# Graph attention on one core: a reordered prologue and end, and the low halves of v made by VectorE alone

## The chip, the cores and the metric

The kernel runs on one NeuronCore of a Trainium2 chip. Its engines are TensorE (PE in the profile; its weight loads are PEld), VectorE (DVE), ScalarE (ACT), GpSimd (POOL) and SyncE (SP), which here only issues DMAs. The metric is the device time of one execution in microseconds (us). The kernel before took 744.91 us, the median of three runs (742.88 to 745.3).

## The reference

```python
h = jnp.maximum(_layernorm(x, axis=-1), 0.0)      # x: 4096 x 256, fp32, eps 1e-5
q, k, v = h @ Wq.T, h @ Wk.T, h @ Wv.T            # each W: 256 x 256
scores = jnp.where(adj.T, q @ k.T, -1e30)         # 4096 x 4096
attn = jnp.where(adj.T, softmax(scores, axis=1), 0.0)
return x + attn @ v
```

The adjacency matrix is boolean, with about one edge in 256. The kernel gets it transposed, one byte per edge.

## The kernel before

**Numbers in two halves.** Matrix operands are float16 pairs: a high half (the value rounded to float16) and a low half (what is left, again in float16). A product of two such operands takes three matmul passes: high by high, high by low, low by high. ScalarE makes high halves out of PSUM, and VectorE or GpSimd makes low halves as value minus high half. The three parts of a product stand in `G_PASSES`, `S_PASSES` and `V_PASSES`.

**What is computed.** q and k are never made. With `a` = Wq^T Wk (scaled), the kernel makes `g` = a applied to h, and a score is g times h. hT (256 features on 2 x 128 partitions, by 4096 nodes) stays in SBUF as `hT_hi` and `hT_lo`; v stays as `vv` (32 chunks of 128 nodes, 256 high and 256 low columns). 32 tiles of 128 query rows then go through three steps: `scores` (48 matmuls of 512 columns, in four pieces of 1024 keys), mask and softmax, and `weigh` (three passes over 32 chunks of keys, with 2 matmuls each). The probabilities (`p_hi`, `p_lo`) are turned by DMA transposes into `pT` before `weigh` can read them.

**The prologue** works on x in eight groups of 512 nodes (four chunks of 128). For one group g, in the order of its data:

1. VectorE: `group_stats` (four `bn_stats`, four `bn_aggr`), ScalarE: `batch_std` (a square root), VectorE: `batch_rstd`, a chain of six instructions on 4 or 8 columns (reciprocal, one Newton step, and the shift), each of which waits for the one before it.
2. ScalarE: `normalise` (four instructions, in place in `x_in`).
3. TensorE: `turn_x` (eight transposes into `g_ps`), ScalarE: `group_hT_hi` (ReLU out of PSUM), VectorE: `group_hT_lo`.
4. TensorE: the scores of the first two tiles (`EARLY`) against this group's keys (12 matmuls), VectorE: `mask_early`, twice.
5. TensorE: `project_v` (24 matmuls into `acc_ps`, the whole of one PSUM tensor), ScalarE: `v_hi_of`. For groups 0 to 3 ScalarE then copies all of `acc_ps` once more, as float32, into `v_f` (line 516, in the space of `p_lo`), and GpSimd subtracts in SBUF (line 394). For groups 4 to 7 (`LATE_V` on) VectorE subtracts straight from PSUM (line 609). The next `project_v` waits until `acc_ps` is read.

A row of names recurs below. **Round g** is one pass of the loops at lines 542, 782 and 947: TensorE does the scores of group g, turns x of group g + 1, projects v of group g. The batches of `batch_rstd` are groups 0, 1, 2, 3, then 4 with 5 and 6 with 7. GpSimd also turns edges into the bias of the mask (`bias_of`, line 369) for tiles 0 to 3.

**Start and end.** Ahead of the rounds TensorE multiplies the two weights, runs two rows of 10 idle matmuls (`BUSY_BEFORE_WEIGHTS`, `BUSY_BEFORE_G`), turns the first group of x (`turn_x(0)`), and makes the first g in two halves (`project_first_g`), with `turn_wv` (the transposes of Wv) between them. At stage i the steady loop does scores of tile i, then weighs tile i - 1. So at the end TensorE does scores of tile 31, weighs tile 30, and weighs tile 31; the last wait for the transposes of tile 31's probabilities.

**What sets the order.** All of it is written by hand: each engine's program is a list, and semaphores tie them. SyncE issues DMAs in order too.

## Time and profile before

| | before |
|---|---|
| median of the runs | 744.91 us |
| the profiled execution | 745.34 us |
| its span | 743.5 us |
| TensorE busy | 727.1 us (98%) |
| ScalarE busy | 472.9 us (64%) |
| VectorE busy | 286.5 us (39%) |
| GpSimd busy | 283.7 us (38%) |
| mean granted clock | 0.998 |

The profiled execution has 1.84 us outside its span. A row of the timeline gives the start, the busy time, the instruction, how many are merged, and in brackets how long the engine had been idle before it and who ended that. The records of one matmul overlap those of the next, so the time of a stretch of matmuls is read as the difference of two starts.

```profile
PE   8789999999999999999999999999999999999997
PEclk9999999999999999999999999999999999999999
```

Each digit is a fortieth of the span (18.6 us): TensorE is short of full only in the first four slices and the last.

### The profile page before, as it was taken

The page shows a single profiled execution, that of the slowest core. Times are in us where ns is not written, and L with a number is a line of the kernel's source. Part 1 is how long each engine was busy: PE and PEld are TensorE (multiplying, and loading weights), DVE is VectorE, ACT ScalarE, POOL GpSimd, SP SyncE. Part 2 cuts the span into 40 slices and gives each one's busy share as a digit, 9 for nine tenths or more (in the row PEclk, how much of TensorE's full clock was granted, in tenths as well). Part 3 has the DMA queues.
Part 4 walks back from the last instruction along what each step waited for, and adds up shares of the span by engine and source line. Part 5 has one row for each costly group of instructions (what it writes and reads, how often), then busy time and mean ns, then how long its engine had stood idle before and what let it go on. Part 6 is the DMA issues. An engine that isn't in the chain of part 4 may idle for free.

```text
span 743.5 us, 12422 instructions
## 1 busy us (share of the span) xinstructions
PE 727.1 (98%) x4038; PEld 399.5 (54%) x4038; DVE 286.5 (39%) x650; ACT 472.9 (64%) x618; POOL 283.7 (38%) x152
## 2 busy tenths in 40 slices
PE   8789999999999999999999999999999999999997
PEld 7456455555555554555555554555555555555556
DVE  4976614333223334333233333323243333223343
ACT  3665957566776666577765666776665667756642
POOL 1443462234444333344442333444422344443320
PEclk9999999999999999999999999999999999999999
DMA  7220878568764666676664667656665777666656
GB/s 256 70 65 1 140 166 157 128 149 157 142 129 111 137 134 138 141 153 124 139 130 107 138 141 155 141 118 137 135 133 114 154 155 147 112 118 139 107 114 123
DMA packets 289241, 97.61 MB, mean 131 GB/s; under 512 B 272064, under 2 KB 285120, under 8 KB 289216
## 3 DMA queue, kind: packets, MB, share of 16 engines
q1 hardware_dynamic: 288944, 97.03, 62.3%
q8 instruction: 14, 0.23, 0.1%
q10 hardware_dynamic: 272, 0.26, 0.1%
q14 instruction: 11, 0.09, 0.1%
HBM read 25.95 MB, written 4.19 MB: 41 GB/s over the span
## 4 chain that ended last, share of the span: by engine, by line
PE 86%; SPq 1%; DMA 1%; issue 0%; DVE 0%; ACT 0%; DVEq 0%
PE score_ps L862 41%; PE acc_ps L901 28%; PE acc_ps L902 14%; PE g_ps L855 2%; DMA pT<-p_lo 1%; SPq L307 1%; SPq L312 1%; ACT p_hi L485 0%; PE acc_ps L898 0%; PE acc_ps L899 0%; DVE attn_scaled L695 0%; DVE y L700 0%; ACT score L478 0%; DVE exp_bias L653 0%; SPq L223 0%
## 5 line engine op out<-in xcount | busy, mean ns | idle before, releaser
L377 POOL TENSOR_TENSOR p_lo<-score,p_hi 128x1024 f16<-128x1024 f32 x120 | 256.6, 2140 | 378.5 <-ACT p_hi L485 377.8
L901 PE MATMUL acc_ps<-vv,pT 128*128 128x512 f16 x992 | 324.0, 379 | 0.0
L478 ACT ACTIVATE score<-score,exp_bias,a_norm 128x1024 f32<-128x1024 f32 x128 | 157.4, 1230 | 198.9 <-DVE exp_bias L653 196.6
L902 PE MATMUL acc_ps<-vv,pT 128*128 128x256 f16 x1024 | 279.1, 273 | 0.0
L862 PE MATMUL score_ps<-hT_hi,gT_hi 128*128 128x512 f16 x512 | 152.8, 380 | 8.0 <-DVE hT_lo L602 6.7
L901 PEld LDWEIGHTS acc_ps<-vv,pT 128*128 128x128 f16 x992 | 97.1, 98 | 117.0
L627 DVE CUSTOM_DVE_ANT_0 score<-score_ps,edge_bias 128x1024 f32<-128x1024 f32 (+1 forms) x32 | 38.0, 1190 | 310.3 <-PE score_ps L862 173.5
L862 PE MATMUL score_ps<-hT_lo,gT_hi 128*128 128x512 f16 x512 | 153.1, 381 | 0.0
L862 PE MATMUL score_ps<-hT_hi,gT_lo 128*128 128x512 f16 x512 | 152.8, 380 | 0.0
L627 DVE CUSTOM_DVE_ANT_0 score<-score_ps,edge_bias,row_max 128x1024 f32<-128x1024 f32 (+1 forms) x104 | 125.8, 1211 | 62.6 <-PE score_ps L862 50.6
L485 ACT ACTIVATE p_hi<-score 128x1024 f16<-128x1024 f32 x128 | 135.3, 1057 | 10.7 <-ACT score L478 8.2
L497 ACT ACTIVATE edge_bias<-edges,masked_bias 128x1024 bf16<-128x1024 uint8 x112 | 119.1, 1136 | 0.0
L902 PEld LDWEIGHTS acc_ps<-vv,pT 128*128 128x128 f16 x1024 | 100.2, 98 | 14.8
L862 PEld LDWEIGHTS score_ps<-hT_hi,gT_hi 128*128 128x128 f16 x512 | 49.8, 98 | 65.0 <-DVE hT_lo L602 7.8
L862 PEld LDWEIGHTS score_ps<-hT_hi,gT_lo 128*128 128x128 f16 x512 | 50.3, 98 | 61.0 <-issue 1.1
L862 PEld LDWEIGHTS score_ps<-hT_lo,gT_hi 128*128 128x128 f16 x512 | 50.2, 98 | 60.7 <-issue 0.6
L505 ACT ACTIVATE low_part<-acc_ps,inv_sums 128x256 f32<-128x256 f32 x31 | 14.3, 462 | 17.1 <-DVE inv_sums L666 9.9
L478 ACT ACTIVATION_READ_ACCUMULATOR score<-score,exp_bias,a_norm 128x1 f32 x128 | 24.0, 187 | 0.0
L371 POOL TENSOR_SCALAR edge_bias<-edges 128x1024 bf16<-128x1024 uint8 x16 | 16.4, 1048 | 19.1 <-DVE row_max L627 10.5
L672 DVE SCALAR_TENSOR_TENSOR attn<-acc_ps,inv_sums,low_part 128x256 f32<-128x256 f32 x31 | 14.9, 480 | 13.3 <-ACT low_part L505 13.3
L420 ACT ACTIVATE pT<-pT,shift_x,rstd 128x256 f32<-128x256 f32 x29 | 15.1, 591 | 7.5 <-DVE shift_x L595 7.5
L622 DVE TENSOR_TENSOR gT_lo<-g_ps,gT_hi 128x512 f16<-128x512 f32 x14 | 9.0, 687 | 24.2 <-ACT gT_hi L470 24.2
(97 smaller groups left out, 322.0 us busy)
## 6 DMA issues: line engine op xcount, KB each, us to landing
edges<-in_adjT SPq DMA_DIRECT2D x32, 512.0 KB, 3.7
x_res<-in_x SPq DMA_DIRECT2D x32, 128.0 KB, 2.4
out<-y SPq DMA_DIRECT2D x32, 128.0 KB, 2.3
pT<-in_x SPq DMA_DIRECT2D x7, 512.0 KB, 6.9
pT<-p_hi SPq DMA_TRANSPOSE x128, 3.3
pT<-p_lo SPq DMA_TRANSPOSE x128, 3.3
pT<-in_x SPq DMA_DIRECT2D x2, 256.0 KB, 4.4
p_hi<-in_Wk ACTq DMA_DIRECT2D x1, 256.0 KB, 3.9
```

The lines of the kernel that those rows point to most:

```text
L371: pool.tensor_scalar(piece(edge_bias[i % 2], g), piece(edges[i % 2], g), -MASKED, MASKED, ALU.mult, ALU.add).then_inc(bias_ready, 1)
L377: pool.tensor_tensor(piece(p_lo, g), piece(score(i, par), g), piece(p_hi, g), ALU.subtract).then_inc(lo_ready, 1)
L420: act.activation(x_in[:, c, :], x_in[:, c, :], ACT.Identity, bias=shift_x[:, c:c + 1], scale=rstd[:, c:c + 1]).then_inc(xn_ready, 1)
L478: act.activation(piece(score(i, par), g), piece(score(i, par), g), ACT.Exp, bias=exp_bias[:, par:par + 1], scale=a_norm[:, 0:1], accum_out ...
L485: act.activation(piece(p_hi, g), piece(score(i, par), g), ACT.Copy).then_inc(hi_ready, 1)
L497: act.activation(piece(edge_bias[par], g), piece(edges[par], g), ACT.Identity, bias=masked_bias[:, 0:1], scale=-MASKED).then_inc(bias_read ...
L627: dve.tensor_tensor_reduce(score(i, par)[:, cols], scores, edge_bias[par][:, cols], 1.0, row_max[:, par, column - 1:column] if column else ...
L672: dve.scalar_tensor_tensor(attn[:, :], acc(par)[:, 0:D], inv_sums[:, par:par + 1], low_part[:, :], ALU.mult, ALU.add).then_inc(attn_ready, 1)
L855: last = pe.matmul(g_ps[:, m, :], a[:, k, m * P:(m + 1) * P], h[:, k, bass.ds(n * BANK, BANK)], start=(i == 0), stop=(i == len(G_PASSES) - 1))
L862: last = pe.matmul(out_bank, g[:, k, r * P:(r + 1) * P], h[:, k, first_key:first_key + BANK], start=(i == 0), stop=(i == len(S_PASSES) - 1))
L901: pe.matmul(acc(par), pT[:, par, 0, c, :], vv[:, c, :], start=(c == 0), stop=False)
L902: last = pe.matmul(acc(par)[:, 0:D], pT[:, par, 1, c, :], vv[:, c, 0:D], start=False, stop=(c == CHUNKS - 1))
```

## The change

Its parts, in the order of the program:

- **First group of x**: the reciprocal root chain (`batch_rstd`) has five instructions in place of six, four in batch 0; VectorE normalises all four chunks of group 0; ScalarE takes its square root ahead of the sum of squares of `a`.
- **First scores earlier**: TensorE does both halves of the first g in a row, then the early scores of group 0, and only then `turn_wv` and `spread_norms`. ScalarE scales Wv and copies `v_scale_row`, which VectorE did.
- **Rounds**: `early_scores` puts the pass that needs the late half (`hT_lo`) last in each bank, and waits for it only there; `turn_x` finishes feature half 0 first, and ScalarE starts on it. Every batch is one group, and `group_stats` of a later group stands at the end of each round of VectorE.
- **v**: all eight low halves are made by VectorE from PSUM (`split_v_lo`). The second copy by ScalarE and the subtraction by GpSimd are gone. GpSimd's biases for tiles 0 and 1 come in pairs, each released by one batch of `rstd`.
- **Tile 2**: VectorE takes the mask of a piece right behind each low half of tile 0.
- **End**: TensorE does scores of tile 31 straight behind those of tile 30, ahead of `weigh(29)`; VectorE, ScalarE and SyncE follow, each with tile 31 ahead of the finishing of tile 29.

```diff
-    LATE_V = XGROUPS // 2
-    BATCHES = [(g, g + 1) for g in range(4)] + [(g, g + 2) for g in range(4, XGROUPS, 2)]
-    BATCH_AT = {0: 2, 1: 3, 2: 4, 4: 5}
+    BATCHES = [(g, g + 1) for g in range(XGROUPS)]
+    BATCH_AT = {0: 2, 1: 3, 2: 4, 3: 5, 4: 6, 5: 7}
...
-            for g in range(LATE_V):
-                if g < PIECES - 1:
-                    bias_of(0, g + 1)
-                    bias_of(1, g + 1)
-                pool.wait_ge(v_read, g + 1)
-                chunks = slice(g * XG, (g + 1) * XG)
-                pool.tensor_tensor(vv[:, chunks, D:2 * D], v_f[g % 2], vv[:, chunks, 0:D], ALU.subtract
-                                   ).then_inc(v_ready, 1)
+            for g in range(PIECES):
+                pool.wait_ge(rstd_ready, g + 2)
+                bias_of(0, g)
+                bias_of(1, g)
...
-                step(dve.reciprocal(rstd0[:, cols], std[:, cols]))
-                step(dve.tensor_tensor(newton[:, cols], rstd0[:, cols], rstd0[:, cols], ALU.mult))
-                step(dve.scalar_tensor_tensor(newton[:, cols], mean_var[:, cols, 1], LN_EPS, newton[:, cols],
+                step(dve.reciprocal(inv_half_std[:, cols], half_std[:, cols]))
+                step(dve.scalar_tensor_tensor(quotient[:, cols], mean_var[:, cols, 1], LN_EPS, inv_half_std[:, cols],
                                               ALU.add, ALU.mult))
-                step(dve.tensor_scalar(newton[:, cols], newton[:, cols], -0.5, 1.5, ALU.mult, ALU.add))
-                step(dve.tensor_tensor(rstd[:, cols], newton[:, cols], rstd0[:, cols], ALU.mult))
-                dve.scalar_tensor_tensor(shift_x[:, cols], mean_var[:, cols, 0], -1.0, rstd[:, cols],
-                                         ALU.mult, ALU.mult).then_inc(rstd_ready, 1)
+                step(dve.scalar_tensor_tensor(std[:, cols], quotient[:, cols], 0.25, half_std[:, cols],
+                                              ALU.mult, ALU.add))
+                last = dve.reciprocal(rstd[:, cols], std[:, cols])
+                if n:
+                    step(last)
+                    last = dve.scalar_tensor_tensor(shift_x[:, cols], mean_var[:, cols, 0], -1.0, rstd[:, cols],
+                                                    ALU.mult, ALU.mult)
+                last.then_inc(rstd_ready, 1)
...
+            def early_scores(g, i, first, late, late_ready):
+
+                passes = [(q, h, k) for q, h in first + late for k in range(KC)]
+                for n, (q, h, k) in enumerate(passes):
+                    if n == KC * len(first):
+                        pe.wait_ge(late_ready, g + 1)
+                    last = pe.matmul(score_ps[g % 2][:, i * BANK:(i + 1) * BANK], q[:, k, i * P:(i + 1) * P],
+                                     h[:, k, g * BANK:(g + 1) * BANK], start=(n == 0), stop=(n == len(passes) - 1))
+                last.then_inc(scores_ready, 1)
...
-                if exists(i):
+                if exists(i) and not is_last(i):
                     scores(i, r)
-                    if r == GT - 1 and not is_last(i):
+                    if r == GT - 1:
                         pe.wait_ge(g_ready, n + 2)
                         project_g(n + 1)
+                if is_tile(i, TILES - 2):
+                    scores(i + 1, r + 1)
...
             project_first_g(0)
-            turn_wv()
             pe.wait_ge(hT_ready, 1)
             project_first_g(1)
+
+            pe.wait_ge(g_hi_ready, 1)
+            for i in range(EARLY):
+                early_scores(0, i, [(gT_hi, hT_hi), (gT_hi, hT_lo)], [(gT_lo, hT_hi)], g_ready)
+            turn_wv()
             spread_norms()
+            turn_x(1)
+            pe.wait_ge(v_scale_ready, 1)
+            pe.wait_ge(wv_ready, 1)
+            project_v(0)
```

VectorE, round 2 before, from its masks on (L627 mask, L589 to L595 the chain of the reciprocal root, L602 low half of hT, L578 and L581 statistics); v's low half of this group is GpSimd's:

```order
L627 ISA score,row_max<-score_ps,edge_bias,row_max 128x512 [waits scores_masked,scores_ready,bias_ready]
L627 ISA row_max 128x1
L589 RECIPROCAL rstd<-std 128x8 [waits var_ready,std_ready]
L590 TENSOR_TENSOR newton<-rstd 128x8 [waits dve_step]
L591 SCALAR_TENSOR_TENSOR newton<-mean_var,newton 128x8 [waits dve_step]
L593 TENSOR_SCALAR newton<-newton 128x8 [waits dve_step]
L594 TENSOR_TENSOR rstd<-newton,rstd 128x8 [waits dve_step]
L595 SCALAR_TENSOR_TENSOR shift_x<-mean_var,rstd 128x8 [waits dve_step]
L602 SCALAR_TENSOR_TENSOR hT_lo<-g_ps,hT_hi 128x512 [waits hT_hi_ready] x2
L578 BN_STATS stats<-pT 128x6 [waits x_loaded6]
```

The same round now, from its start (L616 is the low half of v, L634 the mask, L593 to L601 the chain):

```order
L616 TENSOR_TENSOR vv<-acc_ps,vv 128x4x256 [waits v_hi_ready]
L634 ISA score,row_max<-score_ps,edge_bias,row_max 128x512 [waits scores_masked,scores_ready,bias_ready]
L634 ISA row_max 128x1
L634 ISA score,row_max<-score_ps,edge_bias,row_max 128x512 [waits scores_masked,scores_ready,bias_ready]
L634 ISA row_max 128x1
L593 RECIPROCAL inv_half_std<-half_std 128x4 [waits var_ready,std_ready]
L594 SCALAR_TENSOR_TENSOR quotient<-mean_var,inv_half_std 128x4 [waits dve_step]
L596 SCALAR_TENSOR_TENSOR std<-quotient,half_std 128x4 [waits dve_step]
L598 RECIPROCAL rstd<-std 128x4 [waits dve_step]
L601 SCALAR_TENSOR_TENSOR shift_x<-mean_var,rstd 128x4 [waits dve_step]
L609 SCALAR_TENSOR_TENSOR hT_lo<-g_ps,hT_hi 128x512 [waits hT_hi_ready] x2
L575 BN_STATS stats<-pT 128x6 [waits x_loaded5]
```

The low half of v now opens the round on VectorE, and the chain is one instruction shorter.

TensorE, before, from the second half of the first g (L846) to the early scores of group 0 (L834 the row of norms, L862 scores):

```order
L846 MATMUL score_ps<-hT_hi,a_lo 128x256 x2
L834 MATMUL acc_ps<-norm_diag,ones 128x128 [waits norm_diag_ready]
L834 MATMUL acc_ps<-norm_diag,ones 128x128
L862 MATMUL score_ps<-hT_hi,gT_hi 128x512 [waits g_ready,hT_ready]
L862 MATMUL score_ps<-hT_hi,gT_hi 128x512
L862 MATMUL score_ps<-hT_lo,gT_hi 128x512 x2
L862 MATMUL score_ps<-hT_hi,gT_lo 128x512 x2
L862 MATMUL score_ps<-hT_hi,gT_hi 128x512 x2
```

TensorE now, round 1 (L886 scores, L831 transposes of x, L903 the projection of v):

```order
L886 MATMUL score_ps<-hT_hi,gT_hi 128x512 [waits g_ready,hT_hi_ready]
L886 MATMUL score_ps<-hT_hi,gT_hi 128x512
L886 MATMUL score_ps<-hT_hi,gT_lo 128x512 x2
L886 MATMUL score_ps<-hT_lo,gT_hi 128x512 [waits hT_ready]
L886 MATMUL score_ps<-hT_lo,gT_hi 128x512
L886 MATMUL score_ps<-hT_hi,gT_hi 128x512 x2
L886 MATMUL score_ps<-hT_hi,gT_lo 128x512 x2
L886 MATMUL score_ps<-hT_lo,gT_hi 128x512 [waits hT_ready]
L886 MATMUL score_ps<-hT_lo,gT_hi 128x512
L831 MATMUL g_ps<-ident,pT 128x128 [waits xn_ready,hT_ready]
L831 MATMUL g_ps<-ident,pT 128x128 x7
L903 MATMUL acc_ps<-wvT_hi,hT_hi 128x256 [waits v_ready]
```

The wait for the low half of hT has moved from the first matmul of the scores to the fifth, and the projection of v now waits for VectorE's subtraction of the group before.

SyncE's last rows before, from the last transpose of tile 31 on (L312 turns a low piece, L325 stores a tile, L321 loads its residual):

```order
L312 DMA_TRANSPOSE pT<-p_lo 128x8x128
L325 DMA out<-y 128x256
L321 DMA x_res<-in_x 128x256
L325 DMA out<-y 128x256
```

And now, from the same transpose on (L310 turns, L323 stores, L319 loads):

```order
L310 DMA_TRANSPOSE pT<-p_lo 128x8x128
L323 DMA out<-y 128x256
L319 DMA x_res<-in_x 128x256
L323 DMA out<-y 128x256
L319 DMA x_res<-in_x 128x256
L323 DMA out<-y 128x256
```

The store of tile 29 and the load for tile 30 now stand behind tile 31's transposes, where they stood ahead of them.

## Rows read from the trace of the kernel before

**Rows 1.** TensorE's waits: line, whom for, us in total, times, longest:

```profile
PE score_ps L862 <- DVE hT_lo L602: 6.7, 4, 2.3
PE score_ps L862 <- DVE row_max L627: 1.3, 1, 1.3
```

**Rows 2.** Timeline of TensorE, start to the rounds: start, us, instruction, [idle before]:

```profile
9.37 2.48 PE L936 MATMUL score_ps<-ident,ones 128*128 128x128 f32 x20
11.69 1.04 PE L814 MATMUL g_ps<-ident,pT 128*128 128x128 f32 x8
13.79 0.38 PE L846 MATMUL score_ps<-hT_hi,a_hi 128*128 128x256 f16 x2 [1.07 <-DVE hT_lo L747]
```

**Rows 3.** Timeline of TensorE, rounds 2 and 3, tile 2 and `weigh(0)`:

```profile
35.25 0.60 PE L862 MATMUL score_ps<-hT_hi,gT_hi 128*128 128x512 f16 x2 [2.33 <-DVE hT_lo L602]
...
37.85 1.04 PE L814 MATMUL g_ps<-ident,pT 128*128 128x128 f32 x8
38.73 0.38 PE L882 MATMUL acc_ps<-wvT_hi,hT_hi 128*128 128x256 f16 x2
...
43.84 0.60 PE L862 MATMUL score_ps<-hT_hi,gT_hi 128*128 128x512 f16 x2 [2.33 <-DVE hT_lo L602]
...
48.13 1.04 PE L814 MATMUL g_ps<-ident,pT 128*128 128x128 f32 x8
...
75.75 0.59 PE L862 MATMUL score_ps<-hT_hi,gT_hi 128*128 128x512 f16 x2
...
87.61 0.38 PE L901 MATMUL acc_ps<-vv,pT 128*128 128x512 f16 x1
```

**Rows 4.** Windows: us, busy of PE, PEld, DVE, ACT, POOL, granted clock, DMA share, GB/s:

```profile
44.28:48.13 3.85, 3.85 (x12) 1.45 (x10) 1.95 (x9) 2.23 (x3) 1.54 (x1) 0.56 0.53 170
82.42:707.80 625.38, 625.38 (x3372) 329.95 (x3373) 213.32 (x452) 412.20 (x518) 253.57 (x119) 1.00 0.67 136
```

**Rows 5.** Timeline of VectorE, round 0, GpSimd idle meanwhile from 24.05:

```profile
24.25 0.17 DVE L589 RECIPROCAL rstd<-std 128x4 f32<-128x4 f32 x1
...
25.33 1.28 DVE L602 SCALAR_TENSOR_TENSOR hT_lo<-g_ps,hT_hi 128x512 f16<-128x512 f32 x2
26.53 1.39 DVE L578 BATCH_NORM_STATS2 stats<-pT 128x6 f32<-128x256 f32 x4
...
28.25 1.37 DVE L578 BATCH_NORM_STATS2 stats<-pT 128x6 f32<-128x256 f32 x4
```

**Rows 6.** Timeline of VectorE and GpSimd together, round 2, the chain:

```profile
38.00 2.13 POOL L394 TENSOR_TENSOR vv<-p_lo,vv 128x1024 f16<-128x1024 f32 x1 [4.42 <-ACT p_lo L516]
...
39.06 1.10 DVE L590 TENSOR_TENSOR newton<-rstd 128x8 f32<-128x8 f32 x1
...
40.19 0.97 DVE L591 SCALAR_TENSOR_TENSOR newton<-mean_var,newton 128x8 f32<-128x8 f32 x1
```

**Rows 7.** Timeline of ScalarE, round 1, and its reaction to the shift:

```profile
25.45 2.07 ACT L420 ACTIVATE pT<-pT,shift_x,rstd 128x256 f32<-128x256 f32 x4 [1.01 <-DVE shift_x L595]
27.43 1.00 ACT L515 ACTIVATE vv<-acc_ps 128x1024 f16<-128x1024 f32 x1
```

**Rows 8.** Timeline of VectorE, round 5, the low half of v from PSUM:

```profile
60.15 1.22 DVE L609 TENSOR_TENSOR vv<-acc_ps,vv 128x1024 f16<-128x1024 f32 x1 [1.85 <-ACT vv L518]
61.29 0.74 DVE L627 CUSTOM_DVE_ANT_0 score<-score_ps,edge_bias,row_max 128x512 f32<-128x512 f32 x1
...
62.66 1.29 DVE L602 SCALAR_TENSOR_TENSOR hT_lo<-g_ps,hT_hi 128x512 f16<-128x512 f32 x2
```

**Rows 9.** The chain that ended last, tile 31: its scores, its last turned piece:

```profile
707.98 10.37 PE score_ps L862 x48
...
732.39 5.06 DMA pT<-p_lo
```

**Rows 10.** Timeline of TensorE in the last `weigh`:

```profile
736.33 0.27 PE L902 MATMUL acc_ps<-vv,pT 128*128 128x256 f16 x1
737.59 0.27 PE L898 MATMUL acc_ps<-vv,pT 128*128 128x256 f16 x1 [0.98 <-DMA pT<-p_lo]
```

More of the change, by code:

```diff
@@ L95, in attention_layer @@
                                .rearrange("p (k d) -> p k d", k=KC) for i in range(4))
-        v_f = [p_lo[:, 2048 * i:2048 * (i + 1)].bitcast(F32)
-               .rearrange("p (c d) -> p c d", d=D) for i in range(2)]
         a_hi = sb("a_hi", [P, KC, D], F16)
@@ L427, in group_hT_hi @@
             def group_hT_hi(g):
-                act.wait_ge(xT_ready, g + 1)
-                for k in range(KC):
+                for k, turned_x in enumerate((xT_half_ready, xT_ready)):
+                    act.wait_ge(turned_x, g + 1)
                     hT_hi_of(g, k)
@@ L441, in _ @@
                            scale=OPERAND_SCALE ** -2).then_inc(a_norm_ready, 1)
+            act.wait_ge(inv_a_ready, 1)
+            act.activation(a_hi[:, :, :].rearrange("p k d -> p (k d)"), a_ps[:, :], ACT.Copy,
+                           scale=inv_a_norm[:, 0:1]).then_inc(a_hi_ready, 1)
+            for half, turned_x in enumerate((xT_half_ready, xT_ready)):
+                act.wait_ge(turned_x, 1)
+                cols = slice(half * HALF * P, (half + 1) * HALF * P)
+                act.activation(hT_hi[:, :, cols], xT_half(half), ACT.Relu).then_inc(hT_hi_ready, 1)
             act.wait_ge(wv_loaded, 16)
@@ L535, in _ @@
             split_first_g_hi(0)
+            act.wait_ge(inv_wv_ready, 1)
+            for k in range(KC):
+                last = act.activation(wv[:, k, :], wv[:, k, :], ACT.Copy, scale=inv_wv_norm[:, k:k + 1])
+            last.then_inc(wv_scaled, 1)
+            split_first_g_hi(1)
+            batch_std(1)
+            normalise(1)
+            batch_std(2)
             act.wait_ge(wvT_ready, 1)
@@ L703, in stage @@
                 par = r % 2
-                if is_tile(i, TILES):
+                if is_last(i):
+                    for j in range(PIECES):
+                        mask(i, par, j)
+                    bias_for_exp(i, par, PIECES - 1)
+                    invert_sums(i - 1, 1 - par)
                     for g in range(PIECES):
-                        split_p_lo(TILES - 1, 1 - par, g, last_lo_ready)
+                        split_p_lo(i, par, g, last_lo_ready)
+                    finish(i - 2, par)
+                    return
                 if is_tile(i, TILES + 1):
@@ L757, in _ @@
             normalise_chunk(1)
+            dve.wait_ge(a_norm_ready, 1)
+            dve.reciprocal(inv_a_norm[:, :], a_norm[:, :]).then_inc(inv_a_ready, 1)
+            normalise_chunk(2)
             normalise_chunk(3)
@@ L765, in _ @@
             half_hT_lo(1, hT_ready)
+            chunk_stats(1)
             dve.wait_ge(wv_norm_ready, 1)
-            step(dve.reciprocal(inv_wv_norm[:, :], wv_norm[:, :]))
-            for k in range(KC):
-                last = dve.tensor_scalar(wv[:, k, :], wv[:, k, :], inv_wv_norm[:, k:k + 1], None, ALU.mult)
-            last.then_inc(wv_scaled, 1)
+            dve.reciprocal(inv_wv_norm[:, :], wv_norm[:, :]).then_inc(inv_wv_ready, 1)
             split_first_g_lo(0)
-            group_stats(1)
+            mean_and_var(1)
+            dve.tensor_scalar(neg_a_norm[:, :], a_norm[:, :], -1.0, None, ALU.mult).then_inc(neg_a_ready, 1)
             batch_rstd(1)
+            group_stats(2)
+            mask_early(0, 0)
             dve.wait_ge(wvT_hi_ready, 1)
```

155 lines of the change are left out of this document (67 added, 88 removed).

## The prediction

> **What bounds the kernel now.** I read the table of busy time first: TensorE is busy 727.1 of 743.5 us. The waits of TensorE come next, since a 98% engine can only be helped where it waits. Two entries carry most of what there is to win: 6.7 us for VectorE's low halves of hT in four waits, and 1.3 us for a mask [rows 1]. The windows say where none is: from 82.42 to 707.80 us TensorE is busy 625.38 of 625.38 us at full clock [rows 4]. So the steady loop gives nothing, and everything is decided ahead of 82 us and behind 707 us.
>
> In the first stretch, TensorE leaves its idle matmuls at 11.69 us, turns x without a wait, and waits 1.07 us until 13.79 for VectorE's first low half [rows 2]. Behind that come the rounds. A round without its wait is scores 2.60 us (35.25 to 37.85) and transposes 0.88 us (to 38.73); the projection of v is 24 matmuls at the 0.109 us between starts, 2.62 us; together 6.1 us. The distance between the starts of rounds 2 and 3 is 8.59 us (35.25 to 43.84) [rows 3]. So TensorE waited 2.5 us per round there, for hT_lo. The reader is to see why hT_lo is late. It is VectorE's last product of a chain, and the tiny instructions of the reciprocal root are held: one of 8 columns takes 1.10 us, from 39.06 to 40.16, when GpSimd's subtraction for v runs from 38.00 to 40.13, and the next takes 0.97 us beside GpSimd's bias [rows 6]. Without GpSimd all six take 25.33 - 24.25 = 1.08 us [rows 5].
>
> Round 3 shows the second cost. Its scores took 4.29 us (43.84 to 48.13) in place of 2.60 [rows 3], with the granted clock at 0.56 over 44.28 to 48.13 [rows 4], that is mostly the lower of its two levels, 1.2 GHz, behind two waits of 2.33 us. That is 1.7 us.
>
> At the end, tile 31's scores stop at 718.35, its probabilities are turned by eight DMAs in a row, the last of which lands 5.06 us after 732.39 [rows 9], and TensorE waits for it from 736.44 (the start 736.33 and 0.11) to 737.59, 1.15 us [rows 10].
>
> **The work that is left.** From 13.79 to the first matmul of weigh(0) at 87.61 are 73.82 us. TensorE's work in it: two halves of the first g, 12 matmuls of 0.109 us each, 2.62; the transposes of Wv and the row of norms 0.88; eight scores of 2.59, 20.72; seven transposes of x, 6.1; eight projections, 20.96; tile 2, 10.37 (as tile 31 in [rows 9]). Sum 61.65 us. The other 12.2 us are waits and 1.7 us of clock. The change does not alter this work, only its order, so its gain is 12.2 us less the waits that stay.
>
> **Part by part.**
> *Up to 13.79.* The root chain of batch 0 loses two of six instructions, its square root comes earlier, and VectorE normalises by itself. But TensorE comes to these transposes only at 11.69, out of its idle matmuls, and doesn't wait there [rows 2]: that work hides it all. ScalarE and VectorE then do the same as before behind the transposes. Value 0, with -0.2 and +0.3 as bounds.
> *Group 0, group 1.* The order is now first g (to 16.41), scores of group 0 (ScalarE's and VectorE's halves are ready at about 16.6, the pass that needs the later one runs at 17.3) to 19.0, Wv and norms to 19.88. ScalarE scales Wv ahead of batch 1, an operation that the trace has only on VectorE; ScalarE's nearest rows for 256 columns are 0.52 us each (2.07 for four [rows 7]), so about 1.0 us. Then batch 1's chain ends at 18.6, and four normalisations of 0.5 us end at 20.7: TensorE waits 0.9 us for them. ScalarE's wvT_hi, VectorE's wvT_lo until 22.15: 0.5 us more. Then project_v(0) to 24.8.
> *Rounds 1 to 5.* VectorE's list for one round: low half of v 1.14 and two masks 1.37 [rows 8], the chain, now five instructions, 1.08 x 5/6 = 0.90, hT_lo 1.20 (25.33 to 26.53), statistics 1.72 (26.53 to 28.25) [rows 5]: 6.33 us. The other loop is longer by a little: low half of v, masks and chain 3.41; ScalarE answers 0.1 after the shift, 1.98 to normalise, 1.00 for the high half of v [rows 7], and VectorE starts on the low half at once. Sum 6.49 us. TensorE's work is 6.1. So a round takes 6.5 us with 0.4 us of wait in it, where it took 8.6. ScalarE loses a copy of 1.0 us per round (four of them), which was hidden; GpSimd's subtraction goes, and with it the held chain. GpSimd's bias pairs (2.06 us) are now started by the end of a chain, 5.6 us ahead of the next, so they run beside instructions that read PSUM, where rows of before show no hold. The first low half of v comes at 27.1 to 28.3, behind the statistics of group 3, which costs TensorE 0.1. So project_v(1) starts at 28.4, project_v(6) five rounds later, at 60.85. hT_lo comes ahead of the fifth matmul of its scores, where it is now waited for. VectorE gets four more low halves of v, 4.6 us of work, and that is inside the 6.33 us.
> *Rounds 6 and 7, tile 2.* No statistics are left, TensorE runs without a wait: project_v(7) at 66.0, tile 2 at 68.65, weigh(0) at 79.0. The pause of tile 2 (75.75 to 87.61 less 10.37 is 1.5 us [rows 3, 9]) goes: its first mask stands behind one low half and not behind two and v's; by the same durations it is done at 72.6, and is wanted at 73.8. weigh(0) needs its last piece turned by 86.8, and the eight transposes, paced by ScalarE and VectorE, land by 84 or 85.
> Waits that stay: 0.9 + 0.5 + 0.15 + 5 x 0.41 = 3.6 us. weigh(0) at 13.79 + 61.65 + 3.6 = 79.05: **8.55 us** earlier, the 1.7 of clock among them.
> *The end.* Scores of tile 31 come 10.4 us earlier, and so do its exponentials and transposes, which were late by 1.15 us. SyncE's eight transposes then run about 714 to 725 on the old clock, and weigh(31) wants them from 728.7. What is queued behind them: the store of tile 29 and the load for tile 30 leave at 725 instead of 716, and are wanted at 729. Masks 0 and 1 of tile 31 must be in time for pieces 2 and 3 of its scores: by the pace of the loop each has 1.1 us to spare. **1.15 us**.
> *The steady loop*: 0.
>
> Sum against the profiled execution: 745.34 - 8.55 - 1.15 = 735.6 us. The profiled execution is 0.43 above the median of the runs and within their range (742.88 to 745.3); the lowest may be a run without the fall of the clock. I give 735.6.
>
> Bounds: a round is not under VectorE's and TensorE's 6.1 to 6.3 (-1.0 to -2.0 over five rounds), nor over 7.2 if each handover costs 0.1 more and one instruction is held (+3.6); the first stretch -0.2 to +0.8. The end gives 0 to 1.15. This is 733.6 to 740.
>
> **The rivals.**
> *The clock falls once more or twice.* For it: it fell once before. Against: it fell behind two waits of 2.33 us, and the longest wait that I see left is 0.9. Cost 1.7 each: 737.3 to 739.
> *The chain stays held.* GpSimd's biases run beside a chain after all, or p_lo does. Two instructions held cost 2.0 less 0.3, as in [rows 6]; in two or three of the five rounds this is 3.4 to 5: 739 to 740.6. For it: nothing ties the end of GpSimd's pair to VectorE. Against: 5.6 us lie between.
> *It does not do what it says*: ScalarE's wait moves to another place, for example v's high half behind late statistics, and rounds stay over 8 us. Then only the tile 2 pause and the end are won, 2.6 us: 742.7.
> *Slower: the clock falls in every round.* Seven rounds with short waits in each, 1.7 us a fall, is 11.9 us: 747.5. It is slower by more than can be told from seven falls on, since the gain without the change of clock is 9.7. The trace has one fall behind four waits for hT_lo [rows 1], and that behind the longest, so I hold it for unlikely.
> The Trainium skill has this rule (TensorE: Matmul & The Clock Gate, section "A second HAM failure mode: psum-queue depth-cycling"): short idle times between groups of matmuls, when banks of PSUM are cycled, can make the clock swing between its two levels. This kernel now does just that, with a wait in each round. By that rule the time would be the 747.5 of the last rival, without it 735.6; the trace does not agree so far, since it shows one fall, behind waits of 2.33 us, and none behind the shorter ones.
> A second rule bears on the choice of VectorE for v (SBUF — State Buffer, section "Who interferes with whom"): a VectorE instruction with two SBUF inputs and a GpSimd instruction that reads SBUF exclude each other for a whole instruction, one with a PSUM input does not. The trace agrees where it shows it, with the 1.10 us that ends with GpSimd's. By it the held-chain rival needs an overlap with the new two-input instructions, of which the order leaves none.
>
> **How the numbers follow.** The forecast, 733.6 to 737.3: 0.62. One or two falls of the clock: 0.14. Held chain: 0.11. Not what it says: 0.05. Slower: 0.02. The rest, 0.06, is better than 733.6, if the waits of rounds go altogether. The measurement tells 0.3% from no change, 2.2 us. Faster by that is everything under 742.7: the first three and the last, and part of the fourth, 0.95; the same 0.03, slower 0.02. The range leaves out the better tail and the upper end of the held chain: 733.8 to 739.5.
>
> **What would show it.** TensorE's first matmul of weigh(0) at 79, not 87.6. Waits of 0.3 to 0.5 us for VectorE's v, at line 903, in five rounds, and none over 1 us for hT_lo. The chain 0.9 us long in each round, no instruction of it over 0.3. Granted clock 1.00 in every window of the rounds. Tile 2 without a pause. No wait for pT in the last weigh, and 625 us between, as before. The forecast is wrong if rounds take 7 us or more, if a wait for statistics or for ScalarE's normalisation takes the place of hT_lo's, or if masks of tile 31 stop TensorE at the end.

## The result and the profile after

The kernel after takes 735.06 us (median of 4 runs, 734.58 to 735.57). The kernel before took 745.11 us on the same chip (4 runs, 742.88 to 745.57). The ratio is 0.9867, with a 95% interval of 0.9856 to 0.9879. The forecast was 735.6, with a range of 733.8 to 739.5.

| | after |
|---|---|
| the profiled execution | 734.58 us |
| its span | 732.8 us |
| TensorE busy | 723.9 us (99%) |
| ScalarE busy | 470.8 us (64%) |
| VectorE busy | 285.4 us (39%) |
| GpSimd busy | 274.2 us (37%) |
| mean granted clock | 0.999 |

TensorE's waits, in the view shown in [rows 1] (line, whom for, us in total, times, longest):

```profile
PE acc_ps L903 <- DVE vv L616: 1.1, 5, 0.2
PE score_ps L860 <- DVE hT_lo L757: 1.1, 1, 1.1
PE g_ps L831 <- ACT pT L414: 0.6, 1, 0.6
PE acc_ps L903 <- DVE wvT_lo L786: 0.3, 1, 0.3
```

The 6.7 us for hT_lo and the 1.3 us for row_max are gone from the list. What is left in the rounds is VectorE's low half of v, five times, never over 0.25 us. No wait for `pT` is left at the end.

The timeline of TensorE shows where the rounds lie. A row has its start, busy time, instruction and idle time before:

```profile
13.00 0.38 PE L860 MATMUL score_ps<-hT_hi,a_hi 128*128 128x256 f16 x2 [1.07 <-DVE hT_lo L757]
...
19.87 1.07 PE L831 MATMUL g_ps<-ident,pT 128*128 128x128 f32 x8 [0.62 <-ACT pT L414]
21.26 0.38 PE L903 MATMUL acc_ps<-wvT_hi,hT_hi 128*128 128x256 f16 x2 [0.33 <-DVE wvT_lo L786]
...
33.80 0.39 PE L903 MATMUL acc_ps<-wvT_hi,hT_hi 128*128 128x256 f16 x2 [0.15 <-DVE vv L616]
...
40.31 0.39 PE L903 MATMUL acc_ps<-wvT_hi,hT_hi 128*128 128x256 f16 x2 [0.25 <-DVE vv L616]
...
46.80 0.39 PE L903 MATMUL acc_ps<-wvT_hi,hT_hi 128*128 128x256 f16 x2 [0.24 <-DVE vv L616]
```

The projections start at 33.80, 40.31 and 46.80, so a round takes 6.50 us; the forecast had 6.49, and the kernel before 8.59 [rows 3]. The first `weigh` starts at 78.00.

The windows (us, busy of PE, PEld, DVE, ACT, POOL, granted clock, DMA share, GB/s) stand against [rows 4]:

```profile
13.00:33.00 20.00, 19.06 (x136) 13.59 (x137) 18.07 (x67) 14.44 (x32) 7.35 (x8) 1.00 0.47 155
33.00:59.00 26.00, 25.12 (x179) 17.48 (x178) 23.13 (x73) 18.27 (x32) 5.50 (x6) 1.00 0.14 47
59.00:80.00 21.00, 20.76 (x127) 12.07 (x125) 16.98 (x28) 15.98 (x22) 6.14 (x6) 1.00 0.54 85
80.00:700.00 620.00, 620.00 (x3333) 325.87 (x3331) 212.29 (x453) 407.51 (x510) 252.85 (x120) 1.00 0.66 137
```

The clock is 1.00 in every window where before had a stretch at 0.56, and the steady loop is as full as it was.

VectorE's round, to be read beside [rows 5] and [rows 6] (its timeline, round 2):

```profile
32.52 1.22 DVE L616 TENSOR_TENSOR vv<-acc_ps,vv 128x1024 f16<-128x1024 f32 x1
33.66 0.74 DVE L634 CUSTOM_DVE_ANT_0 score<-score_ps,edge_bias,row_max 128x512 f32<-128x512 f32 x1
...
35.00 0.17 DVE L593 RECIPROCAL inv_half_std<-half_std 128x4 f32<-128x4 f32 x1
35.21 0.17 DVE L594 SCALAR_TENSOR_TENSOR quotient<-mean_var,inv_half_std 128x4 f32<-128x4 f32 x1
...
35.90 1.28 DVE L609 SCALAR_TENSOR_TENSOR hT_lo<-g_ps,hT_hi 128x512 f16<-128x512 f32 x2
```

The chain takes 35.90 - 35.00 = 0.90 us, as forecast; its first two-input instruction takes 0.17 us, where one beside GpSimd's subtraction took 1.10.

**How executions are compared below.** The first matmul of the first g starts at 13.00 here and at 13.79 before [rows 2]. In the other profiled kernels with the same ten idle matmuls it starts anywhere from 12.77 to 14.10. What moves is the product of the two weights ahead of it (eight matmuls that take 1.89 to 2.68 us and start at 5.4 or at 6.0); what makes it move is not known. So a part of each difference in span is in the start alone. I therefore compare "the span behind the first g": before 743.5 - 13.79 = 729.7, after 732.8 - 13.00 = 719.8, a gain of 9.9 us. From the first g to the first `weigh` are 65.0 us (73.8 before), 8.8 less, and from there to the end 654.8 us (655.9 before), 1.1 less.

### The profile page after: what moved, and what is told of

Same layout as the page of the kernel before. It is cut to its first block, busy times and chain, and to the rows that moved or that the text cites. A ratio compares the mean times of both kernels' runs of the same rounds, so it can differ in the third digit from the quotient of the medians.

```text
span 732.8 us, 12423 instructions
## 1 busy us (share of the span) xinstructions
PE 723.9 (99%) x4038; PEld 398.4 (54%) x4038; DVE 285.4 (39%) x655; ACT 470.8 (64%) x618; POOL 274.2 (37%) x148
## 4 chain that ended last, share of the span: by engine, by line
PE 94%; ACT 2%; DVE 2%; DMA 1%; issue 0%; SPq 0%; DVEq 0%; ACTq 0%
PE score_ps L876 42%; PE acc_ps L920 29%; PE acc_ps L921 15%; PE g_ps L869 2%; PE acc_ps L903 2%; PE score_ps L886 1%; ACT pT L414 1%; DMA pT<-in_x 1%; DVE score L634 1%; DVE vv L616 1%; PE acc_ps L917 0%; PE acc_ps L918 0%; ACT vv L504 0%; PE score_ps L957 0%; PE score_ps L860 0%
## 5 line engine op out<-in xcount | busy, mean ns | idle before, releaser
L634 DVE CUSTOM_DVE_ANT_0 score<-score_ps,edge_bias 128x1024 f32<-128x1024 f32 (+1 forms) x32 | 38.1, 1190 | 299.4 <-PE score_ps L876 230.7
L634 DVE CUSTOM_DVE_ANT_0 score<-score_ps,edge_bias,row_max 128x1024 f32<-128x1024 f32 (+1 forms) x104 | 125.5, 1211 | 60.8 <-PE score_ps L876 52.7
L876 PE MATMUL score_ps<-hT_hi,gT_hi 128*128 128x512 f16 x480 | 142.8, 379 | 0.0
L876 PE MATMUL score_ps<-hT_lo,gT_hi 128*128 128x512 f16 x480 | 142.8, 379 | 0.0
L876 PE MATMUL score_ps<-hT_hi,gT_lo 128*128 128x512 f16 x480 | 142.8, 379 | 0.0
L876 PEld LDWEIGHTS score_ps<-hT_hi,gT_lo 128*128 128x128 f16 x480 | 46.9, 98 | 56.7
L876 PEld LDWEIGHTS score_ps<-hT_lo,gT_hi 128*128 128x128 f16 x480 | 46.9, 98 | 56.6
L876 PEld LDWEIGHTS score_ps<-hT_hi,gT_hi 128*128 128x128 f16 x480 | 46.9, 98 | 53.5 <-DVE row_max L634 0.2
```

Source lines behind the costliest of these rows:

```text
L634: dve.tensor_tensor_reduce(score(i, par)[:, cols], scores, edge_bias[par][:, cols], 1.0, row_max[:, par, column - 1:column] if column else ...
L876: last = pe.matmul(out_bank, g[:, k, r * P:(r + 1) * P], h[:, k, first_key:first_key + BANK], start=(i == 0), stop=(i == len(S_PASSES) - 1))
```

## The experiments

Eleven kernels ran, in three groups, each group on one chip together with the kernel before. The kernel before took 744.85 us beside experiments 1, 3, 4 and 6, 745.03 us beside 5, 7 and the two single edits of 8, and 744.75 us beside 2, 9 and the joint kernel of 8. The kernel after itself ran in none of these groups. The kernel before moves by 0.36 us between them (744.75 to 745.11, with the result's), so a difference of 0.4 us from the 735.06 of the kernel after can't be told from none. All eleven compute the whole reference.

### 1. The old end in the kernel after

```diff
-                if is_tile(i, TILES - 2):
-                    scores(i + 1, r + 1)
```
together with the matching branches for the last tile on SyncE, ScalarE and VectorE, as they were before.

> The changed kernel with the end of the kernel before: scores of tile 31 behind weigh(29), then weigh(30), and on VectorE, ScalarE and SyncE tile 31 behind the finishing of tile 29. Theory (the end was late by one wait for the turned probabilities): TensorE waits 1.0 to 1.15 us for pT in the last weigh again, and the time is 736.2, 1.15 above the changed kernel's 735.06. Rival (the end's order is worth nothing, or the new order lost something elsewhere): within 0.3 of 735.06.

Measured: 735.15 us (734.99 to 736.18), the same as after. The span behind the first g is 733.5 - 13.68 = 719.8, the same too. The old end costs nothing here, so the theory missed and its rival holds: TensorE has no wait for `pT` in this trace. The DMA view of the last low piece of tile 31 shows the difference. Its columns are the tile, the queue, the count and the us from issue to landing. First the kernel before, issue at 732.39:

```profile
pT<-p_lo SPq DMA_TRANSPOSE x1, 5.1
```

and the kernel after with the old end, issue at 723.45:

```profile
pT<-p_lo SPq DMA_TRANSPOSE x1, 3.2
```

The issue comes 24.4 us behind the start of tile 31's scores in both (732.39 - 707.98 [rows 9]; 723.45 - 699.07). Only the landing differs, by 1.9 us, and the 1.15 us wait of before [rows 10] fits in that.

### 2. The new end in the kernel before

The reverse of the first experiment:

```diff
+                if is_tile(i, TILES - 2):
+                    scores(i + 1, r + 1)
```
and the branches for the last tile of the other engines.

> The kernel before with the new end alone (the order of the last tile's work as in the kernel after). Theory of the prediction: the end before is late by 1.0 us for the last transpose, so 1.0 to 1.15 us below before, 743.9 us, and no wait of TensorE for the transposed low piece. Rival, from the run that put the old end into the kernel after: the transpose's landing varies from one execution to the next, and the order is worth 0 to 0.3 us: 744.6 to 744.9 us.

Measured: 743.62 us (741.66 to 744.67), ratio 0.9985 (0.9972 to 0.9999). That is 1.1 us less, and the span behind the first g is 742.4 - 13.75 = 728.65, also 1.1 less; the wait for `pT` is gone. So the end was late in the kernel before, as the prediction said, and yet the same end isn't late behind the new prologue. In the run of experiment 9 below, the kernel before with a shorter prologue, the last piece again took 5.0 us, and TensorE waited 0.9 us. In experiment 6 another piece was late: the third low one, issued at 726.90, took 5.0 us, and TensorE waited 0.7 us for it. The last one took 3.7 us, and nothing waited for it.

The traces show what stands beside these late landings. Another queue, of the kind "instruction" in the profile, moves a packet of 16 KB now and then, 14 of them in the execution before. One falls into the landing of the last low piece there (DMA view of 732.3 to 737.5 us; queue, kind: packets, MB, share of 16 engines):

```profile
q8 instruction: 1, 0.02, 1.1%
```

That packet starts 2.9 us behind the issue here and 3.0 us behind it in experiment 9. In experiment 6 it starts 2.5 us behind the late piece, and the two transposes issued behind that piece take 4.2 and 3.7 us. In all thirteen traces the transposes with such a packet within 3 us behind their issue took 4.4 to 4.6 us at the median, those with none within 5 us 3.3. It is no strict rule: in experiment 1 the packet comes 2.7 us behind the issue, and the last piece still lands after 3.2 us; the store behind it then takes 3.8 us, where it takes 2.0 us in the kernel after. No run moves the packet alone, so this is what coincides, and the cause isn't shown.

### 3. v's low halves back on GpSimd

The kernel after, with ScalarE's second copy and GpSimd's subtraction for groups 0 to 3; GpSimd's bias pairs wait for a later chain.

```diff
+                    act.activation(v_f[g % 2], v_ps, ACT.Copy).then_inc(v_read, 1)
...
+                pool.tensor_tensor(vv[:, chunks, D:2 * D], v_f[g % 2], vv[:, chunks, 0:D], ALU.subtract
+                                   ).then_inc(pool_v_ready, 1)
```

> The changed kernel, but the low halves of v of groups 0 to 3 are made as before: ScalarE's second copy in float32, GpSimd's subtraction in SBUF, between its pairs of biases. Theory (GpSimd's 2.1 us hold VectorE's chain of the reciprocal root): a round then has mask 1 done about 1.0 us behind ScalarE's high half, the chain held until 3.1 us, normalising and v's high half behind it, 6.9 us in all where the changed kernel has 6.5; over three or four rounds the time is 1.2 to 1.6 above 735.06, 736.4, and instructions of the chain take over 0.5 us in those rounds. Rival (no hold, VectorE's 1.14 us of subtraction is what sets the round): rounds fall to TensorE's own 6.1 us, and the time is 1.2 to 1.6 below, 733.6.

Measured: 735.72 us (734.83 to 735.95), 0.7 more than after; behind the first g 734.1 - 14.10 = 720.0, 0.2 more. The theory had 1.2 to 1.6 more and its rival as much less; neither came. The timeline of VectorE and GpSimd in round 2 shows that the hold is there:

```profile
33.97 2.13 POOL L400 TENSOR_TENSOR vv<-p_lo,vv 128x1024 f16<-128x1024 f32 x1 [1.87 <-ACT p_lo L521]
...
34.89 1.22 DVE L613 SCALAR_TENSOR_TENSOR quotient<-mean_var,inv_half_std 128x4 f32<-128x4 f32 x1
...
36.64 1.28 DVE L628 SCALAR_TENSOR_TENSOR hT_lo<-g_ps,hT_hi 128x512 f16<-128x512 f32 x2
```

The quotient ends at 36.11, when the subtraction does (36.10), and takes 1.22 us in place of 0.17; in the four rounds 0.54, 1.22, 1.78 and 1.78. But TensorE hardly waits for it (TensorE's waits of this kernel):

```profile
PE score_ps L907 <- DVE hT_lo L628: 0.8, 2, 0.4
```

VectorE's list is shorter by the low half of v, 1.14 us, and that pays for the hold of most rounds. So the part of the change that its name speaks of, v on VectorE alone, brings 0.2 to 0.7 us of the 10, once GpSimd's bias pairs keep clear of the chain as they do here.

### 4. The chain with six instructions again

```diff
+                    step(dve.tensor_tensor(newton[:, cols], inv_half_std[:, cols], inv_half_std[:, cols], ALU.mult))
```
and the old Newton step behind it, for batches 1 to 7.

> The changed kernel with the six-instruction form of the reciprocal root for the batches 1 to 7 (one multiplication and one tensor-scalar instruction in place of the second division; the same number to rounding). Theory (the rounds run at the pace of the loop VectorE's low half of v, masks, chain, ScalarE's normalising and high half of v): each of five rounds and the two batches ahead of them is 0.2 us longer, 1.0 to 1.4 in all, 736.3. Rival (the rounds run at TensorE's pace or VectorE's list has slack): within 0.3 of 735.06.

Measured: 736.51 us (736.04 to 736.79), 1.45 more than after; behind the first g 734.5 - 13.37 = 721.1, 1.3 more. The rounds, by the starts of the projection:

```profile
34.74 0.39 PE L914 MATMUL acc_ps<-wvT_hi,hT_hi 128*128 128x256 f16 x2 [0.30 <-DVE vv L627]
41.43 0.39 PE L914 MATMUL acc_ps<-wvT_hi,hT_hi 128*128 128x256 f16 x2 [0.30 <-DVE vv L627]
48.12 0.39 PE L914 MATMUL acc_ps<-wvT_hi,hT_hi 128*128 128x256 f16 x2 [0.30 <-DVE vv L627]
```

A round is 6.69 us, 0.19 longer, which is the one small instruction. The loop of low half of v, masks, chain, normalisation and v's high half sets the round, as the prediction's second sum (6.49) had it.

### 5. The pass that needs hT_lo waited for at the start

```diff
+                pe.wait_ge(hT_ready, g + 1)
```
ahead of the early scores of each round.

> The changed kernel, but TensorE waits for the low half of hT at the first matmul of each round's scores, as before, not at the fifth. Theory (VectorE's and ScalarE's loop of 6.5 us sets the round, TensorE has 0.4 us in it): the wait moves ahead of the scores, 0.4 to 0.8 us of it, and the one for v's low half goes; the time is within 0.5 of 735.06, at most 0.5 above: 735.4. Rival (the late pass is what frees the rounds): TensorE loses the 0.86 us of four matmuls in each of seven rounds, and the time is 5 above, 740.

Measured: 735.48 us (735.22 to 736.21), 0.4 more than after; behind the first g 734.0 - 13.68 = 720.3, 0.5 more. TensorE's waits:

```profile
PE score_ps L886 <- DVE hT_lo L609: 1.7, 5, 0.7
```

Four of the five are 0.26 us. They take the place of the waits for v's low half, since the loop is VectorE's and ScalarE's. So, in the new rounds, the pass order is worth 0.5 us at most and is not what brought them down.

### 6. The kernel before without idle waits in three rounds

```diff
+                if g in (1, 2, 3):
...
+                    for _ in range({1: 5, 2: 9, 3: 9}[g]):
+                        pe.matmul(score_ps[g % 2][:, 0:P], ones[:, :], ident[:, :], start=True, stop=True)
```

Nothing comes earlier by this: TensorE multiplies constants where it had waited.

> The kernel before, with matmuls of the constants into a free bank of the scores in TensorE's waits ahead of rounds 1, 2 and 3 (5, 9 and 9 of them, 0.23 us each, less than the waits of 1.7, 2.5 and 2.5 us). Theory (1.7 us of the gain are the fall of the clock in round 3, which the waits bring about): the granted clock stays 1.00 and the time is 1.7 below the kernel before, 743.4. Rival (the clock does not depend on these waits, or the fall costs the path nothing): within 0.5 of the kernel before, or above it.

Measured: 742.93 us (741.92 to 743.29, 11 runs), ratio 0.9976 (0.9967 to 0.9985), so 1.9 us less than before; behind the first g 740.6 - 12.77 = 727.8, also 1.9 less. The window 40 to 48 us of the kernel before, and then of this kernel:

```profile
40.00:48.00 8.00, 5.67 (x26) 2.70 (x25) 6.09 (x17) 3.90 (x7) 3.57 (x4) 0.79 0.47 146
```

```profile
40.00:48.00 8.00, 7.68 (x59) 5.92 (x57) 6.68 (x20) 5.39 (x10) 3.27 (x3) 1.00 0.43 149
```

The granted clock stays at 1.00, and the scores of round 3 take 2.6 us again. So the fall of the clock cost 1.7 to 1.9 us, and it came from TensorE's idle time.

### 7. GpSimd's bias pairs beside the chain, in the kernel after

```diff
-                pool.wait_ge(rstd_ready, g + 2)
+                if g == 0:
+                    pool.wait_ge(rstd_ready, 2)
+                else:
+                    pool.wait_ge(scores_masked, EARLY * g + 1)
```

> The changed kernel, with GpSimd's second, third and fourth pair of biases released by the first mask of rounds 1, 2 and 3 (about 0.7 us ahead of VectorE's chain of the reciprocal root) in place of by the end of a chain. Nothing else moves. Theory (an instruction of VectorE with two inputs in SBUF is held while GpSimd reads SBUF, until GpSimd's instruction ends): the chain is held once or twice, by 1.0 to 1.3 us, in three rounds, each of them is longer by that, and the time is 3.0 to 3.6 above the 735.06 of the changed kernel, 738.4. Rival (what was cured is the order of the rounds; a held chain has slack, as the 0.7 us that four subtractions by GpSimd cost): under 1 us above it, 735.6.

Measured: 738.61 us (737.78 to 738.75), 3.55 more than after; behind the first g 736.8 - 14.01 = 722.8, 3.0 more. VectorE and GpSimd in round 2:

```profile
36.50 2.05 POOL L371 TENSOR_SCALAR edge_bias<-edges 128x1024 bf16<-128x1024 uint8 x2 [5.44 <-DVE row_max L637]
...
37.00 0.17 DVE L596 RECIPROCAL inv_half_std<-half_std 128x4 f32<-128x4 f32 x1
37.21 0.34 DVE L597 SCALAR_TENSOR_TENSOR quotient<-mean_var,inv_half_std 128x4 f32<-128x4 f32 x1
37.58 0.97 DVE L599 SCALAR_TENSOR_TENSOR std<-quotient,half_std 128x4 f32<-128x4 f32 x1
```

The two GpSimd instructions take 1.03 us each, so they end at 37.53 and 38.55. The two held ones of VectorE end at 37.55 and 38.55. The reciprocal ahead of them, with one input, runs beside GpSimd and isn't held (0.17 us). The projections of these rounds start 7.49 us apart (35.81, 43.30), 1.0 longer. This is the held-chain rival of the prediction, made to happen. It priced such a round at 1.7 us, two or three of them at 3.4 to 5 us; three cost 3.0 us here. GpSimd's pair starts 0.7 us ahead of the first held instruction, which so loses only 0.17 us (0.34 for 0.17).

### 8. The chain ahead of the masks, and fewer idle matmuls

First the chain alone, in rounds 1 to 5:

```diff
+                if g in BATCH_AT:
+                    batch_rstd(BATCH_AT[g])
```
ahead of the masks and not behind them.

> The changed kernel with VectorE's chain of the reciprocal root ahead of the two masks in rounds 1 to 5. Theory: the loop over ScalarE's normalising loses the 1.37 us of the masks, and VectorE's own list of 6.33 us sets the round in place of 6.50: 0.17 less in five rounds, 0.8 in all, 734.2. Rival (the masks gate TensorE's banks of scores, or hT_lo is late for the fifth matmul): no change or slower, 735.1 to 737.

Measured: 733.82 us (733.47 to 733.95), 1.2 less than after; behind the first g 732.0 - 13.28 = 718.7, 1.1 less. No wait of TensorE for v's low half is left. Its transposes in two rounds of it:

```profile
39.16 1.04 PE L831 MATMUL g_ps<-ident,pT 128*128 128x128 f32 x8
45.49 1.04 PE L831 MATMUL g_ps<-ident,pT 128*128 128x128 f32 x8
```

A round is 6.33 us, VectorE's whole list by the prediction's first sum; in this trace VectorE has no idle time in it.

Then the idle matmuls alone:

```diff
-    BUSY_BEFORE_G = 10
+    BUSY_BEFORE_G = 3
```

> The changed kernel with 3 in place of 10 idle matmuls ahead of the first transposes of x. Theory (these matmuls, 0.116 us each half, are what the first transposes wait for; the chunks of x are normalised 1.5 us ahead of them): TensorE reaches the transposes 1.6 us earlier and waits 0.3 for the chunks; the first g starts 1.2 to 1.4 us earlier, what follows moves with it, and the time is 733.8. Rival 1 (the matmuls keep the clock up): the granted clock is under 1 in the first g, and the time is 735 to 737. Rival 2 (the a halves or hT are late anyway): no change.

Measured: 733.61 us (733.23 to 734.22), 1.45 less than after. Behind the first g 731.8 - 12.00 = 719.8, as after: the whole gain lies ahead of it. Its timeline there:

```profile
9.02 0.91 PE L957 MATMUL score_ps<-ident,ones 128*128 128x128 f32 x6
9.78 1.04 PE L819 MATMUL g_ps<-ident,pT 128*128 128x128 f32 x8
12.00 0.38 PE L860 MATMUL score_ps<-hT_hi,a_hi 128*128 128x256 f16 x2 [1.19 <-DVE hT_lo L757]
```

Three idle matmuls (six records) take 0.8 us and not 2.3, the transposes follow without a wait, and the clock stays at 1.00. The kernel after spends 1.5 us there that no data asks for.

Both together:

> The kernel after with both earlier edits together: the chain from the row sums ahead of the masks in rounds 1 to 5, and three dummy matmuls ahead of the first matmuls of g instead of the larger number. Theory: the first edit takes its 1.2 us from the rounds, the second its 1.4 to 1.5 us from the stretch ahead of the first g; the two stretches follow one another, so the gains add: 735.1 - 1.2 - 1.4 = 732.4 us, no wait of TensorE for vv in the rounds, clock 1.00. Rival: the second gain was mostly the early landing of that one execution, or the chain in the rounds becomes late once the stretch ahead is shorter; then 733.5 to 733.8 us, as each edit alone.

Measured: 732.75 us (732.51 to 733.14), ratio to before 0.9848 (0.9829 to 0.9868). Its first g is at 12.20 and the rest takes 730.9 - 12.20 = 718.7, so each part is there in full. This is 2.3 us less than the kernel after, and the fastest of all.

### 9. Bias pairs released later, in the kernel before

```diff
+                    pool.wait_ge(rstd_ready, g + 3)
```
ahead of GpSimd's bias pairs for rounds 1 to 3. Nothing else of the change is in.

> The kernel before with one edit: GpSimd's bias pairs of rounds 1 to 3 are released later, by the chain of the reciprocal deviations, so that they don't lie behind the subtraction of the low halves and beside the chain. Theory: what made TensorE wait in the rounds of before was the chain on VectorE, held by two of GpSimd's operations in a row; with only the subtraction left the rounds shrink from 8.6 to about 7 us, the waits of 2.3 us and with them the fall of the clock go: some 4.9 us below before, 740.1 us, clock 1.00. Rival: the order of the rounds itself (scores, masks, chain) gives the gain and the bias pairs cost nothing: within 1 us of before, with the clock falling in the third round as before.

Measured: 740.41 us (739.39 to 740.76), ratio 0.9948 (0.993 to 0.9966), 4.3 less than before; behind the first g 738.6 - 13.80 = 724.8, 4.9 less, as expected. Round 2 of it on VectorE and GpSimd:

```profile
36.45 2.13 POOL L395 TENSOR_TENSOR vv<-p_lo,vv 128x1024 f16<-128x1024 f32 x1 [1.86 <-ACT p_lo L517]
...
37.50 1.10 DVE L591 TENSOR_TENSOR newton<-rstd 128x8 f32<-128x8 f32 x1
38.64 0.17 DVE L592 SCALAR_TENSOR_TENSOR newton<-mean_var,newton 128x8 f32<-128x8 f32 x1
```

and its TensorE (the starts of two rounds):

```profile
33.70 0.60 PE L863 MATMUL score_ps<-hT_hi,gT_hi 128*128 128x512 f16 x2 [0.77 <-DVE hT_lo L603]
...
40.67 0.60 PE L863 MATMUL score_ps<-hT_hi,gT_hi 128*128 128x512 f16 x2 [0.71 <-DVE hT_lo L603]
```

The subtraction holds one instruction (1.10 us), the next is free (0.17, where [rows 6] has 0.97 beside the bias). In the kernel before a third instruction is held, which [rows 6] doesn't show:

```profile
41.20 0.99 DVE L593 TENSOR_SCALAR newton<-newton 128x8 f32<-128x8 f32 x1
```

The two biases of the pair take 1.03 us each, from 40.10 to 42.16, and these two instructions end with them. Beyond 0.17 us each they lose 0.80 and 0.82 us, together 1.62, which is the whole difference between the rounds: 8.59 us before and 6.97 us here. The waits of 2.3 us become 0.7, and the clock is 1.00. One added wait on GpSimd brings nearly half of what the whole change does: 1.6 us in each of two rounds, and the 1.7 us of clock.

## Why the prediction was right, and where it was not

The sum came out 0.5 us above the measured median, and most of its steps are in the trace. It was made against the profiled execution, and there it is 1.0 us too high (735.6 and 734.58), 0.8 us of which is the start of the first g. In the bounds, 740 is 735.6 with 0.8 and 3.6 added; an end worth nothing would have added 1.15 more, and was left out.

- **Up to the first g: 0, by -0.2 to +0.3.** The profiled pair differs by 0.8 us (13.79 and 13.00). The change is not the cause as far as the runs can tell: the same code starts its first g between 12.77 and 14.10. The bounds for this term were too narrow; they left out how much the start moves from one execution to the next. And the step called the idle matmuls the work that hides it all, without asking whether they have to be there. Experiment 8 shows that in the kernel after they are on the path, 1.45 us of it. The change had made that room: the last chunk of the first group of x is normalised 2.63 us behind the start of the idle matmuls before (12.00 - 9.37), and 1.43 us behind it after (10.01 - 8.58).
- **Groups 0 and 1: 0.9 and 0.5 us of wait.** The trace has 0.62 and 0.33 us. The transposes of group 1 start 6.87 us behind the first g (19.87 - 13.00), forecast 6.9 (20.7 - 13.79). ScalarE's two scalings of Wv take 0.90 us, forecast 1.0.
- **Rounds: 6.49 us, 0.41 of it wait.** Measured 6.50. The view lists 0.15 to 0.25 us of idle time in a round; it counts from the end of the last matmul and not from its successor's due start, as where it lists 2.33 us for the 2.5 of before. Experiment 4 shows that it is the loop over v's low half that sets it, by adding one instruction; experiment 8 opens that loop and falls to the 6.33 us of VectorE's list.
- **The clock: 1.7 us.** No fall is left, and experiment 6 gives 1.9 us for it alone. The slower rival (a fall in each round) had its condition, short waits in each round, and didn't happen: with five waits up to 0.25 us, of 0.26 to 0.7 us in experiment 5, or three up to 0.8 us in experiment 7, the clock stayed at 1.00. It did so too behind single waits of 1.56 us, ahead of round 1 in the kernel before and in experiment 9. The swinging clock that the section "A second HAM failure mode: psum-queue depth-cycling" of the Trainium skill (TensorE: Matmul & The Clock Gate) describes did not appear with idle times of this size in this kernel; the one fall stood behind the second of two waits of 2.33 us.
- **From the first g to the first weigh: 65.26 us** (79.05 - 13.79). Measured 65.0, so 8.8 us gained where the forecast had 8.55.
- **Tile 2 without a pause.** Its masks start at 70.53, and `weigh(0)` starts at 78.00, 10.4 us behind the start of its scores at 67.64. Right.
- **The end: 1.15 us.** The profiled pair has 1.1, and experiment 2 confirms it in the kernel before. Experiment 1 doesn't in the kernel after, where the old end is worth the same as the new. The term rests on one landing of 5.1 us, which is 3.2 us in experiment 1. As a bound the prediction had 0 to 1.15, which holds; as a sure term it was too firm. That it came out is in part luck: with the old end behind the new prologue the late landing was gone too. What decides the landing stays open; a packet of instructions beside it is all that the traces show.
- **The steady loop: 0.** Right, 620.00 of 620 us.

Where the working left something out is in the share of the parts. The prediction put the 2.5 us wait of a round down to GpSimd's subtraction and its bias together, with two instructions held. There were three, and they lose 0.93, 0.80 and 0.82 us. Experiments 3 and 9 take them apart. With the bias pairs out of the way a round of the old order takes 6.97 us with one instruction held; the round ahead of it takes 7.03 us (26.67 to 33.70) with none held, but with one group of statistics more. In the new order the subtraction costs 0.2 to 0.7 us in total. The bias pairs queued behind it cost 1.6 us in a round and brought the clock down. Put into the kernel before one by one, the release of the bias pairs gives 4.9 of the 9.9 us behind the first g (with the clock), and the new end 1.1. The other 3.8 to 3.9 go to the order of the first groups, the shorter chain and tile 2. That last figure is what is left over and has no run of its own; only the chain has one (1.3 to 1.45 us, experiment 4, in the new loop). The shares also depend on the order of the steps: taken out of the kernel after, the new end is worth nothing (experiment 1).

The rule of the Trainium skill on shared ports (SBUF — State Buffer, "Who interferes with whom"), as the prediction has it, agrees with the rows of experiments 3, 7 and 9: the two-input instruction ends with GpSimd's, and the reciprocal and the instructions that read PSUM go through. The third held instruction of before isn't of that kind: a TENSOR_SCALAR with one tensor input in SBUF took 0.99 us and ended with GpSimd's bias too. So on this evidence two inputs aren't the only way to be held.

## What to carry to other kernels

When a short chain on VectorE is late, look at what GpSimd runs beside it, and count how many of its instructions stand in a row: each one can hold one instruction of the chain until it ends, and a wait that moves the later ones behind the chain may bring much of what a larger rewrite does (here 4.9 of 9.9 us). A term that rests on a single landing of a DMA deserves both ends of the landings seen. Idle work put in to keep the clock up is on the path when the engine leaves it without waiting: try it shorter, and look whether the clock stays.

## What the runs showed of the hardware

- The start of the first g moves by 1.3 us between profiled executions (12.77 to 14.10) with the same matmuls ahead of it. Two single spans can't be compared without taking that out.
- One DMA transpose in the run of eight of the last tile can land after 5.0 us where its neighbours ahead take 3.2 to 3.4, with the same distance between issues: the last in the kernel before, the sixth in experiment 6, none in experiment 1. Late ones mostly stand beside a packet on the queue of instructions; that this is the cause isn't shown.
- A VectorE instruction of four columns takes 0.17 us, and up to 1.78 us beside a GpSimd subtraction of 2.13 us. The granted clock fell once, to 0.56, behind the second of two waits of 2.33 us on TensorE. Behind the first of them, behind a single one of 1.56 us, and behind waits up to 0.8 us in a row of rounds it stayed at 1.00.
